# Two TensorE products given more weight rows: the attention's bias row (33 to 65) and the router's scores (64 to 128)

### What does this kernel compute?

```python
xn = layernorm(x)                                        # no gain, no shift
qkv = xn @ Wqkv.T + b                                    # 32 heads of 8
ctx = (q @ k.T) @ v                                      # linear: no softmax
ctx = group_norm(ctx over head and tokens) * gn_w + gn_b
attn = ctx @ out_w.T + out_b

xm = mix[0]*xn[s-1] + mix[1]*xn[s] + mix[2]*xn[s+1]
h = einsum('bsd,pdm->bspm', xm, W1) + b1                 # 9 paths of 64
y = einsum('bspm,pmd->bspd', h, W2) + b2
scores = tanh(xm @ Wo1 + bo1) @ Wo2 + bo2                # router
ffn = layernorm(xn + y[the path with the highest score]) * gamma + beta
out = x + attn + ffn
```

### Which lines change?

`ROW_PARTS` goes from 33 to 65, so `row_ones`, `row_parts`, `attn_row` and `row_bias` have 65 rows. `part_rows` is one in rows 0, 32 and 64; a `memset` clears row 64 of `row_ones`. The scores take all 128 rows of `router_h` and `wo2`; rows 0 to 63 of `router_h` are cleared once, on VectorE, before the first statistics.

```diff
-ROW_PARTS = 33
+ROW_PARTS = 65
...
             def row_biases():
                 dve.wait_ge(late_in, 16)
-                nc.vector.tensor_copy(row_ones[:, :], part_rows[0:ROW_PARTS, :].to_broadcast([ROW_PARTS, P]))
+                link(nc.vector.tensor_copy(row_ones[:, :], part_rows[0:ROW_PARTS, :].to_broadcast([ROW_PARTS, P])))
+                nc.vector.memset(row_ones[ROW_PARTS - 1:ROW_PARTS, :].bitcast(F32), 0.0)
...
+            def clear_rows():
+                nc.vector.memset(router_h[0:DM, :, :], 0.0).then_inc(rows_cleared, 1)
...
             clear_warm()
             clear_edges()
+            clear_rows()
             x_statistics(0)
...
             def scores(g):
+                pe.wait_ge(rows_cleared, 1)
                 pe.wait_ge(router_ready, g + 1)
...
                 for t in range(GROUP):
-                    last = mm(ps_mask[:, E * t:E * (t + 1)], router_h[DM:P, g, P * t:P * (t + 1)], wo2[DM:P, :],
+                    last = mm(ps_mask[:, E * t:E * (t + 1)], router_h[:, g, P * t:P * (t + 1)], wo2,
                               start=True, stop=True)
```

More of the change, by code:

```diff
@@ L193, in block_kernel @@
             sem(n) for n in ("early_in", "route_in", "late_in", "w1_in", "w2_in", "attn_w_in")]
-        warm_made, half_made, ones_made = [sem(n) for n in ("warm_made", "half_made", "ones_made")]
+        warm_made, half_made, ones_made, rows_cleared = [
+            sem(n) for n in ("warm_made", "half_made", "ones_made", "rows_cleared")]
         dve_done = sem("dve_done")
```

### What did one profiled run look like?

How to read it: one execution, slowest core, us unless ns; L and a number is a source line. 1 busy time by engine, 2 the same in 40 slices (tenths; PEclk the granted TensorE clock), 3 DMA queues, 4 the chain that set the end, 5 groups by cost and what they waited for, 6 DMA issues and landing times.

```text
span 80.1 us, 1030 instructions; the slowest of 8 cores (76.4 to 80.1 us)
## 1 busy us (share of the span) xinstructions
PE 73.1 (91%) x340; PEld 55.1 (69%) x340; DVE 47.8 (60%) x150; ACT 22.7 (28%) x38; POOL 9.7 (12%) x18
## 2 busy tenths in 40 slices
PE   4990599999999999999999999999999999999960
PEld 1320499899888746885855468768888888787740
DVE  1143860458185994497235756188999399683460
ACT  0420446172759495243317440002000000000000
POOL 0030698000000000000000002004001212030000
PEclk9999555799999999999999999999999999999999
DMA  1954299999700000000000000000000000003343
GB/s 18 264 167 113 38 303 251 235 274 297 278 10 8 0 0 0 0 0 0 0 0 0 0 8 0 0 0 0 0 0 0 0 0 0 0 28 112 131 164 102
DMA packets 3223, 5.61 MB, mean 70 GB/s; under 512 B 457, under 2 KB 2706, under 8 KB 3090
## 3 DMA queue, kind: packets, MB, share of 16 engines
q1 hardware_dynamic: 2498, 4.94, 21.3%
q10 hardware_dynamic: 720, 0.60, 2.6%
HBM read 4.49 MB, written 1.05 MB: 69 GB/s over the span
## 4 chain that ended last, share of the span: by engine, by line
PE 85%; DMA 7%; DVE 2%; ACTq 1%; ACT 1%; issue 0%; DVEq 0%
PE ps_bank L849 22%; PE ps_bank L888 22%; PE ps_bank L827 10%; PE ps_bank L790 9%; DMA x_sb<-x 7%; PE ps_bank L938 4%; PE ps_bank L906 3%; PE ps_bank L815 3%; PE ps_bank L862 2%; PE ps_bank L797 2%; PE ps_bank L1000 1%; PE ps_bank L954 1%; PE ps_bank L949 1%; PE ps_bank L964 1%; PE ps_bank L923 1%; DVE x_stats L454 1%
## 5 line engine op out<-in xcount | busy, mean ns | idle before, releaser
L849 PE MATMUL ps_bank<-xm,w_sb 128*128 128x256 f32 (+1 forms) x60 | 18.8, 454 | 0.0
L888 PE MATMUL ps_bank<-w_sb,hm 128*128 128x256 f32 (+1 forms) x80 | 17.7, 380 | 0.0
L888 PEld LDWEIGHTS ps_bank<-w_sb,hm 128*128 128x128 f32 (+1 forms) x80 | 15.1, 190 | 2.1
L849 PEld LDWEIGHTS ps_bank<-xm,w_sb 128*128 128x128 f32 x60 | 10.8, 190 | 4.7 <-issue 3.8
L827 PE MATMUL ps_bank<-xn 128*128 128x257 f32 (+1 forms) x32 | 8.3, 426 | 3.1 <-ACT xn L315 3.1
L827 PEld LDWEIGHTS ps_bank<-xn 128*128 128x128 f32 x32 | 7.0, 259 | 4.6 <-ACT xn L315 3.6
L528 DVE SCALAR_TENSOR_TENSOR hm<-chosen,late_sb,ps_bank 128x512 f32<-128x512 bf16 (+1 forms) x10 | 7.1, 739 | 1.6 <-ACT ps_bank L347 1.6
L347 ACT ACTIVATE ps_bank<-ps_bank,early_sb 128x512 f32<-128x512 f32 (+1 forms) x10 | 6.4, 652 | 4.2 <-PE ps_bank L849 4.1
L454 DVE BATCH_NORM_STATS2 x_stats<-x_sb 128x6 f32<-128x256 f32 x8 | 3.0, 416 | 4.9 <-DMA x_sb<-x 4.9
L289 POOL TENSOR_TENSOR z_rstd<-z_var,minus_half 128x2 f32<-128x2 f32 x4 | 3.4, 855 | 20.2 <-DVE z_var L662 20.2
L1007 PE MATMUL ps_bank<-warm 128*128 128x512 bf16 x13 | 4.7, 534 | 1.2 <-DVE warm L694 1.2
(11 more groups left out here) (109 smaller groups left out, 92.9 us busy)
## 6 DMA issues: line engine op xcount, KB each, us to landing
attn_w_sb<-attn_w SPq DMA_DIRECT2D x1, 1280.0 KB, 9.6
late_sb<-late SPq DMA_DIRECT2D x1, 768.0 KB, 11.9
out<-x_sb SPq DMA_DIRECT2D x3, 256.0 KB, 2.3
w_sb<-w SPq DMA_DIRECT2D x1, 640.0 KB, 4.7
x_sb<-x ACTq DMA_DIRECT2D x4, 128.0 KB, 5.7
x_sb<-x SPq DMA_DIRECT2D x4, 128.0 KB, 3.7
w_sb<-w SPq DMA_DIRECT2D x1, 512.0 KB
out<-x_sb SPq DMA_DIRECT2D x2, 128.0 KB, 1.7
```

Source lines behind the costliest of these rows:

```text
L849: last = mm(ps_h[n][:, toks], w1_sb[:, c, chunk(j)], xm[:, c, GT * g + PT * first:GT * g + PT * (first + pairs)], start=(c == 0), stop=(c ...
L888: last = mm(ps, hm[0:r, g, j, toks], w2_sb[0:r, j, :], start=(j == 0), stop=(j == LAST))
```

### How fast was the old version?

| what | value |
|---|---|
| time, median of 3 (lowest, highest) | 81.87 us (80.75, 81.93) |
| the profiled execution: its own time | 81.88 us |
| the profiled execution: span of the slowest core | 80.1 us |
| spans of the eight cores | 76.4 to 80.1 us |
| granted clock of the eight cores | 0.955 to 1.0 |
| PE busy, 67.5 to 77.5 us | 9.90 of 10.00 us |
| PE busy, 20 to 67.5 us | 47.5 of 47.5 us |
| DVE busy, 67.5 to 77.5 us | 6.32 of 10.00 us |
| `memset` of `warm` on DVE, 128x256 words, at 0.85 us | 0.27 us |
| last DVE addition | 77.51 to 77.93 us |
| 256 KB of output, issue to landing | 2.3 us |

### What was predicted before the run?

The prediction took the kernel as bound by TensorE from about 20 us to the end. Gains of 2.85 us in the attention and 0.4 us in the scores, sum 3.2 us, gave 78.7 us, range 77.8 to 79.9 us.

### What happened to the run time?

The edit saved 4.6% of the run time.

| | before | after |
|---|---|---|
| time, median (lowest, highest) | 81.9 us (80.75, 82.12), 6 runs | 78.05 us (77.7, 79.45), 6 runs |
| ratio, 95% interval | | 0.954 (0.949 to 0.958) |
| the profiled execution: its own time | 81.88 us | 77.91 us |
| the profiled execution: span of the slowest core | 80.1 us | 76.1 us |

The changed kernel is faster by 4.6% (4.2 to 5.1%). A time is the median of all executions, while a ratio and its interval compare only executions in the fast state, in which neither die lags the other at a lower clock, so the two can differ by some tenths of a microsecond. This is the page of the changed kernel (PEclk is the granted clock in tenths).

A forecast was written before the change was run, and what follows sets the result against it.

The forecast's parts named there:

- a toll of 0.39 us: Attention halves on TensorE: the bias row costs some 0.39 us beyond its own step, going into and out of the 33-row shape.
- 73 weight rows as full height: Ffn products: every fifth has 73 weight rows, 0.22 us each with no break, so 65 rows should count as full too.
- the change of height: TensorE in the attention: the toll is on changing between small and full height of weights, and goes with 65 rows.
- 3.0 us on the attention: Attention products: eight halves with seven and a half tolls give 3.0 us, not all of which arrives.
- 2.4 us up to VectorE's third addition: Attention: VectorE idled 1.72 us before the third pair's addition, so it follows up to there, six tolls or 2.4 us.
- 0.45 us behind it: After the third addition: VectorE's additions and last combine take about 2.4 us where 2.84 us pass, 0.45 us more gained.
- the scores 0.4 us: Scores on TensorE: into and out of 64 rows twice, up to 0.2 us an edge; half counted, 0.4 us.
- VectorE's wait for x: VectorE before the first statistics: clearing router_h, an estimated 1.1 us, fits into the 2.58 us wait for x.
- the 3.2 us of the forecast: Whole kernel: 2.85 us from the attention and 0.4 us from the scores, summed to 3.2 us.

### Why was the prediction right?

It gave 78.7 us (77.8 to 79.9) and faster by over 2%; 78.05 us was measured, and 79.23 us when the changed kernel was timed again. The main cause is the one it named: a toll of 0.39 us on every stay of TensorE in a small shape of weights, paid eight times on the path that sets the end. With the bias row alone changed the kernel took 79.63 us beside 81.97 us, ratio 0.971, and from the first scores to VectorE's last addition it needed 50.4 us in place of 53.4 us, as much as with both changes.

- The prediction took 73 weight rows as full height and so 65 too. Right, and the step is sharper than that: with 64 rows for the bias product half a pair of attention took 1.20 us, with 65 rows 0.82 us, and the whole kernel took 81.76 us with 64.
- It read the toll as paid for the change of height and not for the product. Right: with the two 33-row products of each pair of token tiles put side by side a pair took 2.01 us in place of 2.42.
- It put 3.0 us on the attention, of which 2.85 us arrive, 2.4 us up to VectorE's third addition and 0.45 us behind it, since VectorE's queue then ends last. The order of the waits was right, but from the first attention product to VectorE's last addition it was 2.3 us (10.34 to 8.02). Two things were mis-sized. The third addition waits for six halves, but the first has no toll behind a row product yet: five and a half tolls, 2.1 us, not 2.4. And that addition came 0.38 us late in the changed kernel, which nothing in the profile of before could show; with the clearing moved from VectorE to GpSimd it came 0.39 us behind its product in place of 0.77. Behind the third addition 0.57 us came in place of 0.45 (2.84 to 2.27).
- It gave the scores 0.4 us. Right on TensorE (0.46 us, by pieces 0.20, 0.09, 0.08 and 0.09), and with the scores alone changed the kernel took 81.83 us beside 81.97 us (ratio 0.994, 0.988 to 0.999). In the full change all but 0.1 us of this is lost again in that late addition: from the first scores to VectorE's last addition it is 50.4 us with the bias row alone and with both.
- It missed that the product that makes the bias row (`output_row`) has `ROW_PARTS` as the width of its weights. It went from 33 to 65 columns, over the same boundary, and it and the product behind it took 0.31 us less.
- It let the clearing of `router_h` fit into VectorE's wait for x. Right: it took 0.91 us, and 1.33 us of waiting were left behind it.

From the first scores to the end of VectorE's last addition the changed kernel gained 3.0 us (53.39 to 50.39), another 0.1 us where the first scores begin, and it lost 0.1 us between that addition and the end: 3.0 us, beside the 3.2 us of the forecast. The further 0.8 us of the first measurement is not shown to be the change's, and as far as the runs show it was luck. It lies ahead of the first scores, where a core loses 1.16 us when the granted clock is at its lower level, half of full speed, during much of twelve Gram products (0.64 over them in place of 1.00), and the time is that of the slowest core. In the first measurement five of the six runs of the changed kernel had no core with such a long stretch (lowest clock 0.965 or more); when it was timed again six of seven had one (0.951 or less), and the gain was 2.6 us. Why it was rare in the first set was not found; with the scores and the clearing alone changed the first Gram product started at 7.68 to 9.70 us over the cores, no earlier than the 7.16 to 9.19 us of before.

### What carries over to other kernels?

Read the distance between starts of matmuls around every odd shape, not their durations: a product, or a group of them, with 64 or fewer weight rows or columns between full ones costs 0.2 to 0.4 us here (0.39 us in the attention, more than three full products' steps), and giving it 65 rows or more, the added ones zero, takes the toll away. Look for all uses of such a constant, as both height and width count; where padding isn't possible, put the small products next to each other; here two neighbours with the same weights paid one toll between them. When a gain on eight cores is larger than the stages explain, compare the granted clock of the slowest cores before looking for a mechanism.

### What did the runs show of the hardware?

- The boundary is sharp: with 64 weight rows in the bias product half a pair of attention takes 1.20 us, with 65 rows 0.82 us. The toll falls on both sides: the bias product starts 0.21 us after its forerunner in place of 0.12, and the next two start 0.31 and 0.22 us later in place of 0.12 each.
- It holds for columns of the weights too: the four products of `output_row` take 0.98 us with 33 columns, 1.01 us with 64 and 0.86 us with 65, and the eight behind them 1.92, 1.92 and 1.73 us.
- Two 33-row products in a row start 0.22 us apart, where full ones start 0.12 us apart; the pair still costs 0.41 us less in all (2.01 in place of 2.42 us).
- One memset more in VectorE's program, at 1.3 us, made an addition at 71 us start 0.38 us late, on all eight cores alike and again in the repeat, where the bias product had 65 rows. With 33 or 64 rows the same memset delayed nothing: the addition came 0.49 us behind its product with it and without it.
- The last store can be late: in the kernel with the small products side by side and in the one that clears on GpSimd, nine of sixteen cores issued it 0.7 to 1.2 us after the last addition, each 0.18 to 0.20 us after the end of an 8 KB load on an instruction queue that took 1.8 to 2.1 us. The tie is read from the traces' DMA records, not tested.
